# Gathered attention and a routed mixture joined in one block: routing inside the tile loop, logits by key, results scattered to the output

## The edit

Both stages become one function. Only the first batch is prepared ahead of the tile loop; the next batch's preparation is cut into pieces that run between the tiles, all through one bank. Logits are now computed twice: once as before, by query, for the maxima alone, and once by key, already turned, as a matmul for each head whose stationary operand holds the head's key rows and the negated maximum's row, so that the exponential is taken straight out of the bank. Routing (statistics, picks, ranks) runs in five lots of 4, 4, 4, 2 and 2 tiles inside the loop. Each expert has a region of its own, so that a row's place doesn't depend on later counts; the region is emptied under the layers of stage two by 135 copies of 132 KB. The row carries the residual sum, alpha and the token's number. In the block loop w1 (copied into a fixed tile by ScalarE) is the stationary operand, so the hidden layer comes out turned, and each block's finished rows are scattered to the output.

```diff
 # windowed_layers, SyncE, per tile slot
+for i in range(2 * u, min(2 * u + 2, REGION)):
+    sp.dma_start(sorted_h[i * P:(i + 1) * P, :], const_h[:, C_EMPTY:C_EMPTY + ROW]).then_inc(emptied, 16)
 # attention, VectorE
-nc.vector.tensor_tensor(lg[:, at, :], split(bk_l[g][:, 0:GROUP * CTX], CTX), repeat_last(nm[:, u % 2, at], CTX), ALU.subtract)
+nc.vector.tensor_reduce(nm[:, u % 2, at:at + GROUP], split(bk_l[g][:, 0:GROUP * CTX], CTX), AX.X, ALU.max, negate=True)
 # attention, TensorE, 16 per tile
-last = nc.tensor.transpose(bk_t[q % 2][0:CTX, n * P:(n + 1) * P], pr[:, u % 2, GROUP * q + n, :], ident)
+last = nc.tensor.matmul(bk_t[q % 2][0:CTX, n * P:(n + 1) * P], kbd[:, b % 2, a, h, :], stacks[a][:, b, t * P:(t + 1) * P])
 # attention, ScalarE
-nc.scalar.activation(pr[:, u % 2, at, :], lg[:, at, :], ACT.Exp)
-nc.scalar.activation(pT[:, u % 2, q, :], bk_t[q % 2][0:CTX, :], ACT.Copy)
+nc.scalar.activation(pT[:, u % 2, q, :], bk_t[q % 2][0:CTX, :], ACT.Exp)
 # tile loop, TensorE (order of the pieces)
+for u in range(LAST + 2):
+    b, t = u // TILES, u % TILES
+    if u + 1 < NT: logits(u + 1)
+    if u < NT: probs_t(u, 0)
+    if 2 <= u < NT + 2: out(u - 2)
+    if u < NT: probs_t(u, 1)
+    if 1 <= u <= NT: attended(u - 1)
+    if t == 0 and b + 1 < B: queries(b + 1)
+    if u < NT: probs_t(u, 2)
+    if 1 <= u <= NT: by_token(u - 1)
+    if t == 0 and b + 1 < B: scores(b + 1)
+    if t == 1 and b + 1 < B: counts(b + 1)
+    if t == 3 and b + 2 < B: normed_t(b + 2)
+    for k in route(u, 3): rank(k)
+    for k in route(u, 2): affinity(k)
+    for k in route(u, 1): route_t(k)
+    if u + 1 < NT: highest(u + 1)
+    if u < NT: probs_t(u, 3)
+    if 1 <= u <= NT: attended_tt(u - 1)
 # block loop, TensorE
-nc.tensor.matmul(bk_h[i % 2][:, :], xT[:, i % 2, :], w1s[:, bass.ds(e, 1), :])
+for f in range(FCH):
+    last = nc.tensor.matmul(bk_h[i % 2][f // 2][:, (f % 2) * P:(f % 2 + 1) * P], ow[:, i % 2, f * P:(f + 1) * P], xT[:, i % 2, :])
-for f in range(FCH):
-    last = nc.tensor.transpose(bk_t[f // 2][:, (f % 2) * P:(f % 2 + 1) * P], h[:, i % 2, f * P:(f + 1) * P], ident)
 # block loop, SyncE and GpSimd
+at = sp.value_load(place[0:1, i:i + 1], min_val=0, max_val=REGION - 1)
+sp.dma_start(xin[:, i:i + 1, :], sorted_rows[:, bass.ds(at, 1), :]).then_inc(x_in[i], 16)
+pool.indirect_dma_start(out_rows, bass.IndirectOffsetOnAxis(ap=to[:, i:i + 1], axis=0),
+                        y[:, i % 4, :], None, bounds_check=NT * P - 1, oob_is_err=False).then_inc(stored[i % 4], 16)
-for u in range(NT):
-    pool.indirect_dma_start(yg[:, u, :], None, expert_h[:, :],
-                            bass.IndirectOffsetOnAxis(ap=pos[:, u:u + 1], axis=0)).then_inc(y_in[u // TILES], 16)
```

More of the change, by code:

```diff
@@ new lines, in gathered_mixture @@
+        rone = m.sb("route_onehot", [P, NT, EXPERTS])
+        cum = m.sb("tokens_before", [P, NT + 1, EXPERTS])
+        ranks = m.sb("ranks", [P, TILES, EXPERTS])
+        ex = m.sb("exp", [P, NT])
+        ex1 = m.sb("exp1", [P, NT])
+        homes = m.sb("expert_rows", [P, EXPERTS])
+        edges = m.sb("block_edges", [P, NT])
+        upto = m.sb("expert_up_to", [P, EXPERTS, EXPERTS])
+        over = m.sb("count_over", [P, EXPERTS, NT])
+        nblk = m.sb("blocks_of", [P, EXPERTS])
+        left = m.sb("blocks_left", [P, EXPERTS])
@@ L1272, in gathered_attention @@
         bk_f = bk_t + [bk_o, bk_y]
[L1274 to L1285, removed]
+        bk_p = bk_l[3]
@@ L1288, in gathered_attention, with fronts, route, tiles_of @@
         row0 = const[:, C_ROW0:C_ROW0 + P]
+        iota = const[:, C_IOTA:C_IOTA + 80]
+        upper, tokens = extra[:, 0:P], extra[:, P:P + NT]
+        sorted_rows = sorted_h.rearrange("(i p) d -> p i d", p=P)
+        out_rows = out_h.rearrange("b s d -> (b s) d")
         scale = float(np.float32(1.0) / np.sqrt(XDH).astype(np.float32))
+        half = P // 2
+        sides = (slice(0, half), slice(half, P))
+        maxes = (slice(half, half + SIDE), slice(0, SIDE))
+        stacks = (low, high)
+        first = [lot.start for lot in LOTS]
+        size = [len(lot) for lot in LOTS]
+        LAST = NT + 4
+        def fronts(u):
+            b, t = u // TILES, u % TILES
+            return {0: [("queries", b + 1), ("scores", b + 1)], 1: [("counts", b + 1)], 2: [], 3: [("normed", b + 2)]}[t]
+        ready = [lot.stop + 1 for lot in LOTS]
+        def route(u, after):
+            return [k for k in range(len(LOTS)) if ready[k] + after == u]
+        pieces = [("normed", 0), ("queries", 0), ("scores", 0), ("normed", 1), ("counts", 0)]
+        before, where = [], {}
+        for u in range(LAST + 2):
+            before.append(len(pieces))
+            mine = [p for p in fronts(u) if p[1] < B]
+            mine += [("rank", k) for k in route(u, 3)] + [("affine", k) for k in route(u, 2)] + [("route", k) for k in route(u, 1)]
+            for p in mine:
+                where[p] = u
+            pieces += mine
+        nth = {p: n + 1 for n, p in enumerate(pieces)}
         def by_tile(a, b):
             return a[:, b * SEQ:(b + 1) * SEQ]
+        def tiles_of(a, k):
+            return a[:, first[k] * P:(first[k] + size[k]) * P]
         with nc.Block() as block:
@@ new lines, in row_parts @@
+                def row_parts(k):
+                    at = slice(first[k], first[k] + size[k])
+                    pool.wait_ge(z_done, k + 1)
+                    nc.gpsimd.tensor_tensor(out=rows[:, at, P:2 * P], in0=split(tiles_of(xv, k), P), in1=split(tiles_of(sv, k), P),
+                                            op=ALU.add).then_inc(sum_done, 1)
+                    pool.wait_ge(rrstd2, k + 1)
+                    for u in LOTS[k]:
+                        last = nc.gpsimd.tensor_scalar(rows[:, u, 0:P], cols(sv, u * P, P), rmv2[:, u, 0:1], rrs2[:, u:u + 1],
+                                                       ALU.subtract, ALU.mult)
+                    last.then_inc(xn_done, 1)
@@ new lines, in scatter @@
+                def scatter(k):
+                    pool.wait_ge(token_done, 1)
+                    pool.wait_ge(sum_done, k + 1)
+                    pool.wait_ge(xn_done, k + 1)
+                    pool.wait_ge(alpha_done, k + 1)
+                    pool.wait_ge(pos_done, k + 1)
+                    for u in LOTS[k]:
+                        pool.indirect_dma_start(sorted_h[:, :], bass.IndirectOffsetOnAxis(ap=pos[:, u:u + 1], axis=0),
+                                                rows[:, u, :], None).then_inc(scattered, 16)
@@ new lines, in _ @@
+                nc.gpsimd.tensor_copy(rows[:, :, 2 * P + 1], tokens).then_inc(token_done, 1)
+                pool.wait_ge(own_done, 1)
+                by_head(0)
+                for u in range(LAST + 2):
+                    b, t = u // TILES, u % TILES
+                    for k in route(u, 0):
+                        route_first(k)
+                    for k in route(u, 1):
+                        route_second(k)
+                    if t == 2 and b + 1 < B:
+                        by_head(b + 1)
+                    if t == 2 and b + 2 < B:
+                        inverse(b + 2)
+                    for k in route(u, 1):
+                        row_parts(k)
+                    for k in route(u, 3):
+                        scatter(k)
@@ L1313, in _ @@
+                token(0)
+                for i in range(BLOCKS):
+                    if i + 1 < BLOCKS:
+                        token(i + 1)
+                    store(i)
+                for n in range(4):
+                    pool.wait_ge(stored[n], 16 * len(range(n, BLOCKS, 4)))
             @block.scalar
@@ new lines, in strength, with ranked @@
+                def strength(k):
+                    at = slice(first[k], first[k] + size[k])
+                    act.wait_ge(rtop_done, k + 1)
+                    nc.scalar.activation(ex[:, at], rtop[:, at, 0], ACT.Exp, scale=-1.0).then_inc(exp_done, 1)
+                def ranked(k):
+                    act.wait_ge(piece_full, nth["rank", k])
+                    wait(act, row_done, k)
+                    nc.scalar.activation(ranks[:, 0:size[k], :], split(bk_p[:, 0:size[k] * EXPERTS], EXPERTS), ACT.Copy).then_inc(piece_done, 1)
@@ L1338, in probs_t, with highest @@
+                def highest(u):
+                    b, t = u // TILES, u % TILES
+                    act.wait_ge(max_full, u + 1)
+                    for a in range(2):
+                        last = nc.scalar.activation(stacks[a][maxes[a], b, t * P:(t + 1) * P], bk_l[0][maxes[a], 384:384 + P], ACT.Copy)
+                    last.then_inc(max_done, 1)
                 def probs_t(u, q):
@@ new lines, in _ @@
+                    if t == 3 and b + 2 < B:
+                        normed_t(b + 2)
+                    for k in route(u, 3):
+                        ranked(k)
+                        strength(k)
+                    for k in route(u, 2):
+                        affinity(k)
+                    for k in route(u, 1):
+                        route_t(k)
```

(128 more changed lines are left out.)

1004 lines of the change are left out of this document (455 added, 549 removed).

## The computation

```python
# third stage, on q = layernorm(x), kv = ctx: 16 heads of 8
qp = q @ Wq.T
idx = argmax(qp @ kv.T)              # one of 77 keys for each of 512 queries
mk, mv = split(kv[idx] @ Wkv.T)      # 512 gathered keys, so at most 77 kinds
attn = softmax(heads(qp) @ mk.T / sqrt(8))
x = x + concat(attn @ mv) @ Wc.T
# fourth stage, on z = layernorm(x): 8 experts, one for each token
eid = argmax(z @ centroids.T)
alpha = sigmoid(sum(z * centroids[eid]))
xln = layernorm(z) * ln_g[eid] + ln_b[eid]
x = x + z + alpha * (relu(xln @ w1[eid] + b1[eid]) @ w2[eid] + b2[eid])
```

## The kernel as it stood

| What, by the trace | us |
|---|---|
| first transpose of a weight of the third stage starts | 1824.24 |
| first logits start (four batches prepared) | 1853.47 |
| last residual of the attention starts | 2045.79 |
| first statistics of the mixture start | 2047.88 |
| first scatter of rows starts | 2081.22 |
| first block's transpose starts | 2113.76 |
| last block's rows are written from | 2189.05 |
| end | 2224.2 |

### Its profile

How to read it: one execution, slowest core, us unless ns; L and a number is a source line. 1 busy time by engine, 2 the same in 40 slices (tenths; PEclk the granted TensorE clock), 3 DMA queues, 4 the chain that set the end, 5 groups by cost and what they waited for, 6 DMA issues and landing times. The chain is left out here.

```text
span 2224.2 us, 76642 instructions
## 1 busy us (share of the span) xinstructions
PE 1968.2 (88%) x31783; PEld 1328.2 (60%) x31783; DVE 1461.0 (66%) x2646; ACT 1401.0 (63%) x2766; POOL 1411.5 (63%) x1800
## 2 busy tenths in 40 slices
PE   5659999999999999999999999999999967887293
PEld 4526666666666666666666666666666645554262
DVE  2367777777778778787776877777877635333421
ACT  1167787677776777777777777777777722332041
POOL 1167888778887788887788877888778610001302
PEclk9779999999999999999999999999999966555596
DMA  2011111112110021101201112111101100001311
GB/s 90 0 25 38 61 45 29 38 29 75 32 38 29 29 82 32 31 28 38 76 29 31 29 38 76 28 31 32 34 29 29 31 7 0 1 0 32 99 40 47
DMA packets 55114, 82.88 MB, mean 37 GB/s; under 512 B 13140, under 2 KB 40042, under 8 KB 54002
## 3 DMA queue, kind: packets, MB, share of 16 engines
q1 hardware_dynamic: 53746, 75.88, 11.5%
q0 software_dynamic: 1024, 2.10, 0.3%
HBM read 25.66 MB, written 5.11 MB: 14 GB/s over the span
## 5 line engine op out<-in xcount | busy, mean ns | idle before, releaser
L1068 PE MATMUL b_bank_proj<-layer_weights,b_stream_t 128*128 128x512 f32 x1152 | 588.5, 612 | 34.2 <-DVE b_plain_moved L942 18.1
L942 DVE TENSOR_TENSOR b_plain_moved<-b_bank_proj,b_rope 128x1024 f32<-128x1024 f32 x384 | 463.9, 1219 | 189.0 <-ACT b_squares L828 137.1
L753 POOL TENSOR_TENSOR b_rotated<-b_plain_moved 128x1024 f32<-128x1024 f32 x192 | 453.8, 2363 | 23.6 <-DVE b_plain_moved L942 18.6
L768 POOL TENSOR_TENSOR b_rotated<-b_rotated,b_inv_norm 128x1024 f32<-128x1024 f32 x192 | 365.3, 1903 | 15.6
L859 ACT ACTIVATE b_k_t<-b_bank_shared 64x512 f32<-64x512 f32 x384 | 226.5, 590 | 125.9 <-PE b_bank_shared L1076 123.5
L828 ACT ACTIVATE b_squares<-b_bank_proj 128x512 f32<-128x512 f32 x384 | 229.3, 597 | 115.6 <-PE b_bank_proj L1068 111.2
L1068 PEld LDWEIGHTS b_bank_proj<-layer_weights,b_stream_t 128*128 128x128 f32 x1152 | 186.1, 191 | 135.9 <-issue 44.9
L773 POOL TENSOR_TENSOR b_probs<-b_probs,b_inv_sum 128x512 f32<-128x512 f32 x192 | 200.5, 1045 | 87.2 <-DVE b_inv_sum L963 85.8
L1076 PE MATMUL b_bank_shared<-const_tables,b_rotated 128*128 128x128 f32 x1536 | 233.2, 277 | 22.0 <-POOL b_rotated L768 21.9
L850 ACT ACTIVATE b_q_t<-b_bank_shared 64x512 f32<-64x512 f32 x384 | 225.6, 588 | 34.3 <-PE b_bank_shared L1076 31.5
L1076 PEld LDWEIGHTS b_bank_shared<-const_tables,b_rotated 128*128 128x128 f32 x1536 | 178.1, 141 | 113.4 <-issue 99.2
(11 more groups left out here) (319 smaller groups left out, 2929.1 us busy)
## 6 DMA issues: line engine op xcount, KB each, us to landing
b_v_shifted<-b_v SPq DMA_DIRECT2D x96, 384.0 KB, 3.5
layer_weights<-L_ffn_Wqkv SPq DMA_DIRECT2D x6, 1536.0 KB
b_v_shifted<-b_v SPq DMA_DIRECT2D x72, 128.0 KB, 3.4
d_w<-L_ffn_w SPq DMA_DIRECT2D x16, 256.0 KB, 5.6
layer_weights<-L_ffn_Wo SPq DMA_DIRECT2D x6, 512.0 KB
layer_weights<-L_ffn_W SPq DMA_DIRECT2D x6, 341.0 KB
sorted_rows<-d_zero SPq DMA_DIRECT2D x1, 1472.0 KB, 7.6
expert_rows<-d_sorted_out SPq DMA_DIRECT2D x23, 64.0 KB, 1.5
```

Source lines behind the costliest of these rows:

```text
L753: nc.gpsimd.tensor_tensor(out=turned[:, k, :], in0=pm[:, k, 0, :], in1=pm[:, k, 1, :], op=ALU.add).then_inc(add_done, 1)
L768: nc.gpsimd.tensor_tensor(out=tk, in0=tk, in1=repeat_last(rn[:, k, :], DH), op=ALU.mult).then_inc(rope_done, 1)
L942: nc.vector.tensor_tensor(to, src.to_broadcast(shape), tab.to_broadcast(shape), ALU.mult).then_inc(mul_done, 1)
L1068: nc.tensor.matmul(out, xs[:, b, t * P:(t + 1) * P], w, start=True, stop=True).then_inc(proj_full, 1)
```

## Measured

Faster: a run takes 5.1% less time than it did.

The changed kernel takes 2110.81 us (median of four runs, 2107.74 to 2114.05), the kernel before 2223.35 (2221.99 to 2225.08) beside it: a ratio of 0.9494 [0.9477, 0.9511], so 112.5 us less. Its profiled execution took 2114.05 us, with a span of 2112.3.

A forecast was written before the change was run, and what follows sets the result against it. The prediction took TensorE to hold the attention loop at the low clock, with waiting chains behind it. Savings of 40 (routing), 30 (scattered store), 8 (blocks), 10 (preparation) and 30 (loop) made 118: 2105 us, range 2060 to 2170.

The forecast's parts named there:

- The failed step: Attention loop: denser matmuls replacing 16 transposes a tile raise the low clock; a tile takes 10 us, about 30 saved.
- The second failed step: Attention loop: pieces of the next batch and the routing add some 1.5 us per tile at the high clock.
- The way to slower that the prediction feared: Attention loop: clock stays at 0.50, a tile costs 18.0 us, only 75 saved elsewhere: about 2245 us; chance of slower 0.06.
- The 1.9 us a tile: Attention loop, in the slower case: the wait for the subtraction goes, taking 1.9 us off a tile.
- Preparing one batch ahead instead of four: Ahead of the attention loop: preparing one batch, not four, saves an estimated 10 of the 29.2 us.
- Routing in the loop: Behind the loop: routing and scatters of all but the last two tiles move in; 40 of 65.9 us saved.
- Scattering each block to the output: After the last block: the gather back becomes one scattered store landing in 2.45 us; 30 us saved.
- The 35.2 us: Kernel's end: time from the landing of the last block's rows at 2189.05 to 2224.2, the gather back.
- Blocks: 8 us saved: Block loop: each of 23 blocks loses four transposes (0.44 us) and keeps its matmuls; about 8 of 75.3 us saved.
- Emptying the region hides: Under the layers: 17.8 MB of copies that empty the region, spread there, should hide.

## Afterwards

### Why the time came out where it was forecast, and which step was wrong

Four stretches are meant below: the loop (from the first logits to the attention's last residual), the gap behind it (to the first block's transpose), the blocks (to the end of the last block's matmuls) and the way out (to the end).

The prediction of 2105 us (2060 to 2170) held the measured 2110.81. That is partly luck: its loop came out as forecast for another reason than the one it gave, with errors that cancelled.

**The main cause.** The largest gain is the new order inside the attention loop: the logits, maxima and exponentials of a tile are made a tile ahead, and other products of TensorE stand between the parts of a tile that wait for each other. That order alone, with all instructions of the kernel before, took 2135.03 us against 2223.27, 88.2 us less; the loop fell from 192.3 to 103.5. Of these 89 us, 78 are TensorE's busy time (164.4 to 86.4) and 11 its idle time (27.9 to 17.1). The granted clock in the loop went from 0.54 to 0.98 (80 us of the middle), a tile's TensorE time there from 10.0 to 4.9 us, its idle time from 1.4 to 0.8. The prediction's sum had no term for the order at all.

**The failed step: that 16 full matmuls in place of a tile's 16 transposes raise the clock, so that a tile takes 10 us instead of 12, about 30 saved.** The loop did lose 29.4 us, but not by that. Matmuls alone, in the kernel before, raised the clock from 0.54 to 0.87 and gained 11.6 us in all, since each leaves two records where a transpose left one, and the waits stayed. The order alone reached 0.98 with 16 transposes a tile still in place, and matmuls on top of it cost 9.5 us: the 256 transposes kept TensorE busy for 41.8 us, the matmuls in their place for 69.1. Taking the logits by key out of the changed kernel again moved the time by 1.5 us, less than the spread of the runs, whether routing ran in the loop or after it. The Trainium skill, "TensorE: Matmul & The Clock Gate", Part 4 (PE-mode transpose), says that the high clock doesn't engage for transpose mode. The run with matmuls alone agrees in direction (0.54 to 0.87 with the kind of instruction exchanged); the run with the order alone does not (0.98 over 1860 to 1940 us, with 35.7 of these 80 us in transposes), and the measurement decides: among other products, spaced so, transposes did not hold the clock down.

**The second failed step: 1.5 us a tile (24 us) for the added pieces, which prepare the next batch, and the routing.** Order and matmuls, with nothing added to the loop, left it at 111.6 us; the changed kernel's is 162.9, so the added work costs some 51 us. TensorE is busy for some 32 of them (106.9 to 138.7) and idle for some 20 (4.6 to 24.2); the longest waits are for GpSimd's keys of the next batch (11.3 us in three waits) and for the routing's normalised rows (7.6 in four). Some 29 of the 51 go with the routing (162.9 against 134.0 with the routing put after the loop). The rest, 22, is the preparation of three batches cut into the loop; it is not a clean figure, since the softmax differs too. With the old softmax (exponentials by query, then 16 transposes) on both sides and the routing late, the preparation costs 34 (137.1 against 103.5). This is where the expected gain of the order went.

So the loop went from 192.3 us to 103.5 by the order, to 111.6 with matmuls for transposes and to 162.9 with the added work, where the prediction had one gain of 30.

**The way to slower that the prediction feared, the clock staying at 0.50,** did not come: it was 0.94 over the changed loop. The 1.9 us a tile that it took off for a wait for the subtraction is shown by no run; in the kernel before TensorE's wait once a tile was for the copies of the probabilities (12.5 us in 16 waits, the longest 1.9).

**Preparing one batch ahead instead of four: 10 us saved, it said.** It saved 4 to 5. From stage two's last copy to the first logits it is 34.1 to 34.9 us in the four kernels that prepare four batches, and 29.1 to 30.2 in the six that prepare one: a quarter of the batches takes nearly nine tenths of the time. The start of the first logits does not show this (1853.47 before, 1855.19 after), because stage two ended 5.8 us later in the profiled execution of the changed kernel, the slowest of its four. What was moved into the loop is paid for there.

**Routing in the loop: 40 us saved in the gap.** The gap lost 41.5 us, as forecast. Net it is worth 10 by the medians: with the routing put after the loop the kernel took 2120.88 us instead of 2110.81, with the gap 44 longer and the loop 29 shorter.

**Scattering each block to the output: 30 us saved.** By the trace the way out lost 31.1 us. With the gather put back the kernel took 2145.85 us, 35.0 more: the way out was 30.2 us longer, and the blocks 6.3, by a wait for a store that stood behind the loads of the blocks, which that version made itself. This step was right. (The 35.2 us that the prediction counted from the landing of the last block's rows run from the start of that store, which took 1.50.)

**Blocks: 8 us saved.** 11.6 by the trace: a block's period went from 3.08 to 2.50 us. The four transposes alone, 0.44 us in 23 blocks, are 10.1; the 8 was set too low against its own row.

**Emptying the region hides.** It does as far as the runs can tell: another 135 copies gave 2108.51 us. The runs spread by 6 to 11 us, so a cost of some 2 us would not show.

**The sum, from the order alone (span 2132.4) to the changed kernel (2112.3).** The loop gives 59.4 us back (103.5 to 162.9), the gap saves 41.5, blocks and way out 42.4, the preparation 4.3, and stage two ended 8.7 later in the profiled execution: 20 less in all. The order (88.2 us) and the scattered store (30) are thus worth more than the whole 112.5, and the added work in the loop takes back more than the shorter gap returns.

**What stays open.** Why the old order held the clock down was not isolated, nor which of the moves on the three engines matters. Idle time as such does not tell the two apart: TensorE idled 12.3% of the stretch in the kernel before at 0.54, 14.5% with the order alone at 0.98. What differs by the traces is that the once-a-tile wait on the probabilities' copies is gone, and that each group of four transposes stands between other products. Nor was a kernel run with the loop of the order alone (four batches ahead, no pieces) and the changed kernel's end.

### What to carry to other kernels

Before changing what an in-order engine does, try the order: look for a wait that returns once in every pass of the loop, run that dependency a pass ahead, and watch the granted clock as well as the waits, since most of the gain here (10.0 to 4.9 us of TensorE a tile) was in the clock and not in the idle time. A loop that is nearly full once its order is right has little free room: work moved into it to shorten a gap or a preparation is paid for there, so price it at the loop as it will be (29 us for 44 here), and ask by how much the part left ahead gets shorter (34 to 30 us for a quarter of the batches). Measure a stretch between two marks of its own, as the end of an earlier stage can move by more than the gain (5.8 us here). A low clock beside a special kind of instruction is no proof that the kind is the cause; exchange the kind alone and the order alone.

### What the hardware showed unexpectedly

In the attention loop TensorE was listed as busy for 88% of a stretch of 80 us and granted a mean clock of 0.54 there; with the order of the same instructions changed it was 86% busy and granted 0.98. The share of busy time did not tell which clock was granted.

Ahead of the loop, VectorE's normalisation of the second batch took 4.41 us in the changed kernel, two of its four instructions 3.84 and 3.65 us, overlapping (the median is 0.34), while GpSimd cleared two tiles, 1.80 us each. The timeline, start and length, then engine and operation:

```profile
1835.46 1.80 POOL L1514 MEMSET c_low_queries_max<- 128x2048 f32 x1
1835.54 4.41 DVE L1714 TENSOR_SCALAR c_normed<-residual,c_mean_var,c_rstd 128x128 f32<-128x128 f32 x4 [1.48 <-POOL c_rstd L1454]
1837.20 1.80 POOL L1515 MEMSET c_high_queries_max<- 128x2048 f32 x1
```

The Trainium skill, "SBUF — State Buffer", section "SBUF: two separate sides", describes a pair of ports that GpSimd and some of VectorE's instructions share, and that one instruction holds to its end while the other waits. The trace fits it: the longest instruction lasted about as long as both clears (3.84 against 3.60 us). What the clears cost the kernel was not measured by itself; with the old softmax, which needs none of them, the preparation took 29.1 us instead of 30.2, with other differences beside.

GpSimd's indirect DMAs cost it about 0.96 us each, and where they follow closely it pauses 1.8 to 2.5 us after every third or fourth (2.01 us from 2021.26, 2.22 from 2036.50 in the changed kernel; 1.81 in the scatters and 2.15 to 2.51 in the gathers of the kernel before). Where other work of GpSimd stands behind them in its queue, as the reciprocal standard deviation (rstd) of the routing's last lot does, it waits for all of them.
